# A wait for landing at each fourth scatter of rows, in three of eight half batches

## The chip, the cores and the metric

The kernel runs on one core of a Trainium2 chip. The metric is the device time of one execution in microseconds (us). The core has five engines with instruction queues of their own: TensorE (PE; its weight loads are PEld), VectorE (DVE), ScalarE (ACT), GpSimd (POOL) and SyncE (SP). They meet only through semaphores, which one side counts up and another waits on. Transfers between memory and the chip run on 16 DMA engines.

## The reference

The input `x` is 4 batches of 1024 tokens of 256 numbers. First comes a cross attention: the normed tokens are the queries, the keys and values come from the tokens and from a context of 77 rows, with 4 heads of 64; its output is added to `x`. Then a layer of 64 experts, of which each token takes 8, is added. What matters here is how tokens reach the experts:

```python
e = topk_idx.reshape(-1)                      # 4096 tokens x 8 experts
oh = jax.nn.one_hot(e, E, dtype=jnp.int32)
pos = jnp.take_along_axis(jnp.cumsum(oh, 0) - 1, e[:, None], 1)[:, 0]
valid = pos < CAP                             # CAP = 256 rows per expert
buf = jnp.zeros((E, CAP + 1, h), x.dtype).at[e, pos_c].set(x[token])[:, :CAP]
g = jnp.einsum('ech,ehi->eci', buf, w_gate)
```

Each expert takes its first 256 tokens in the order of the tokens; later ones are dropped. So the later a batch, the fewer of its rows are written at all.

## The kernel before

**Attention.** The 4 batches `b` are halved by queries (`x` is 0 or 1; 512 queries, four tiles `q` of 128 tokens), and each half is worked in two blocks `pr` (two heads each; in the last half, half of the queries each). A block is nine steps over the keys: `scores` on PE (L1278, L1280; in the last half L1270, L1273), the exponential on ACT (L1507, L1510), `values` on PE (L1302; in the last half L1297). In between PE makes the row maxima for a later block (L1222, L1235), which DVE reduces (L1637, L1657), and turns the queries with their maxima (`qb`, L1249). After a block ACT copies the sums out (L1524, L1527, L1528) and DVE divides (L1682, L1683).

**Routing.** After both blocks of a half come the output projection (PE L1314), the residual (DVE L1687), the second norm (ACT L1539, `rows`), the logits (PE L1321, L1327; ACT L1547, L1554), and the choice of 8 experts and a slot for each on DVE (L1707 to L1790). Then GpSimd writes the half's rows to `slot_rows` in memory, one indirect DMA for each tile `q` and rank `k`: 32 in a half, 128 rows of 321 numbers each, all by line L1069. Slots past an expert's 256 rows are out of bounds and are not written. A scatter adds 16 to the semaphore `scattered0` or `scattered1` (by `x`) when it has landed.

**Order.** The class `Plan` works out a fixed order for each engine's queue. On GpSimd the rows of halves (0,0) to (1,1) stand among the preparation of the next batch's keys, and of each pair the first waits for a given step of `values` (`paced`, L1067). From half (2,0) on, `paced` gives None; then GpSimd has nothing in its queue but scatters and two `residual` tasks, which add the bias to `xres` (L1134). The rows of half (3,0) are written in two parts of 16, with a `residual` between them; those of the last half, (3,1), in parts of 16, 8 and 8.

**Who waits for scatters.** The norm on ACT and the slot numbers on DVE wait for the same half of the batch before (`scattered{x}` at 512 b). SP waits for all scatters before it loads the experts' rows, and then the 64 experts run to the end of the kernel. SP also loads weights of the experts early, after block (2,1,1), after (3,0,1) and after (3,1,1).

Of the kernel before, what the change touches and what calls it, by code (L numbers as in the profile page):

```python
# [18 lines left out]
B, S, D = 4, 1024, 256  # L19
# [12 lines left out]
E, TOPK, G, TG, CAP = 64, 8, 8, 4, 256  # L32
# [67 lines left out]
HALF_SCATTERS = 16 * QT * TOPK  # L100
PHASE = 2 * NKT * PR
KEY_PACE = 4
ROOM = 1


LAST_MAXIMA = ((0, 12), (17, 29), (33, 50))
# [6 lines left out]
class Plan:  # L113
# [81 lines left out]

    def put(self, t, first, after=(), room=ROOM):


        first = max([first, self.newest.get(t[0], first)] + [self.at[k] + hop for k, hop in after])
        cost = COST[t[0]]  # L200

        def over(g):
            return max([0.0] + [self.load.get((e, g), 0.0) + c - SLOT for e, c in cost.items()])

        g = min(range(first, first + room + 1), key=over)
        self.slots.setdefault(g, []).append(t)
        for e, c in cost.items():
            self.load[(e, g)] = self.load.get((e, g), 0.0) + c
        self.at[t] = self.newest[t[0]] = g
        return g  # L210
# [329 lines left out]
    def paced(self, b, x, q, k):  # L540

        if (b, x) < (B - 2, 0):
            return NKT * PR * (2 * b + x + 2) + (TOPK * q + k) // 2

    def normed(self, at):
        b, pair = at // KEY_PAIRS, at % KEY_PAIRS
        return ("norm_q" if pair < KEY_PAIRS - 1 else "norm", b, pair, "pool")
# [151 lines left out]
def program(nc, a, out, slot_rows, sums, s, ctx):  # L699
# [122 lines left out]
    plan = Plan()  # L822
# [84 lines left out]
    with ExitStack() as inner, nc.Block() as block:  # L907
# [118 lines left out]
        def _(pool):  # L1026
# [33 lines left out]
            def scatter(b, x, q, k):  # L1060
                n = part_no[(b, x, q)]
                if k == 0:
                    pool.wait_ge(s["slots_made"], n + 1)
                    pool.wait_ge(s["rows_made"], n + 1)
                    pool.wait_ge(s["hn_made"], QT * (2 * b + x) + q + 1)
                    pool.wait_ge(s["filled"], 16 * FILLS)
                if plan.paced(b, x, q, k) and k % 2 == 0:  # L1067
                    pool.wait_ge(s["values_done"], plan.paced(b, x, q, k) + 1)
                pool.indirect_dma_start(  # L1069
                    out=slot_rows, out_offset=bass.IndirectOffsetOnAxis(ap=slot_idx[x][:, q, k:k + 1], axis=0),  # L1070
                    in_=rows[x][:, q, :], in_offset=None, bounds_check=E * CAP - 1,
                    oob_is_err=False).then_inc(s[f"scattered{x}"], 16)

            for t in plan.order["pool"]:
                kind = t[0]
                if kind == "norm":
                    b, pair = t[1:]
# [11 lines left out]
                elif kind == "split":  # L1089
                    b, j = t[1:]  # L1090
# [6 lines left out]
                elif kind == "norm_q":  # L1097
                    b, pair = t[1:]
# [6 lines left out]
                elif kind == "lo":  # L1105
                    b, pair = t[1:]
# [6 lines left out]
                elif kind == "ql":  # L1113
                    b, pair = t[1:]
                    at = KEY_PAIRS * b + pair
                    tiles = key_order(b)[2 * pair:2 * pair + 2]
                    x = tiles[0] // QT
                    pool.wait_ge(s["hi_made"], at + 1)
                    if b > x:

                        wait_full(pool, ("qb", b - 1 - x, x, PR - 1, 1))
                    for i in range(2):
                        mine = slice(PR * i, PR * (i + 1))
                        ins = pool.tensor_tensor(queries(b, x)[1][:, :, tiles[i] % QT, 0:DH].rearrange(
                            "p (g e) d -> p g e d", e=2), raw_pairs(at)[:, mine],
                            quarters[:, mine, 0:4:3, :].bitcast(F32), ALU.subtract)
                    ins.then_inc(s["ql_made"], 1)
                elif kind == "residual":
                    b, x = t[1:]
                    if (b, x) == (0, 0):  # L1130
                        pool.wait_ge(s["misc_in"], 16 * 4)
                    pool.wait_ge(s["xres_loaded"], 16 * (2 * b + x + 1))
                    for j in range(QT):
                        pool.tensor_tensor(xres[:, j, :], xres[:, j, :], bo[:], ALU.add  # L1134
                                           ).then_inc(s["xres_based"], 1)
                elif kind == "scat":
                    scatter(*t[1:])
# [730 lines left out]
```

## Time and profile before

| | |
|---|---|
| median of 3 runs | 1167.37 us (1163.96 to 1167.48) |
| the profiled execution | 1164.12 us, span 1162.3 us |
| granted TensorE clock, mean | 0.888 |
| busy | PE 77%, DVE 57%, POOL 53%, ACT 40% |
| rows of halves (0,0) to (1,1) written | 258 to 588 us |
| rows of (2,0), (2,1), (3,0), (3,1) written | 590 to 633, 671 to 716, 746 to 805, 817 to 867 us |
| experts | 868 us to the end |

The span is the time from the first to the last instruction; what lies around it is 1.8 us. Times in rows count from the start of the span. Busy is the time in which an engine works on something; instructions that only wait or issue are not counted. An idle time is put down to what ended it; "remote" or "another core or an unknown queue" stand where no recorded instruction ended shortly before the wait did, and "issue" where no wait is seen at all. The granted clock is a share of 2.4 GHz, so 0.5 is the lower of the two levels, 1.2 GHz.

### The profile page before, as it was taken

How to read it: one execution, taken by the hardware profiler on the slowest of the kernel's cores; microseconds unless marked ns; L12 is line 12 of the kernel's file. 1: busy time of each engine (PE TensorE's matmuls, PEld its weight loads, DVE VectorE, ACT ScalarE, POOL GpSimd, SP SyncE). 2: the span in 40 equal slices, each digit the busy share in tenths (PEclk: the TensorE clock that was granted, in tenths of full speed). 3: DMA queues.
4: the chain of work that ended last, by engine and by line, in shares of the span. 5: the costliest groups of instructions: out<-in, count | busy, mean ns of one | idle time of the engine just before them, and what ended most of it. 6: DMA issues, size and time to landing. Idle time of an engine off the chain costs nothing.

```text
span 1162.3 us, 13512 instructions
## 1 busy us (share of the span) xinstructions
PE 899.2 (77%) x3944; PEld 638.7 (55%) x3944; DVE 659.9 (57%) x1953; ACT 463.6 (40%) x931; POOL 616.3 (53%) x571
## 2 busy tenths in 40 slices
PE   2779999899999999989984975866109999888300
PEld 1445666556666656566542644755108888677200
DVE  4475657976888874978752645733623444333206
ACT  3834675645674546664530522322103333222000
POOL 4630323215866635755665073245555888888840
PEclk9969999989999999999985986967559999999755
DMA  7739601113222322101262102000618999888689
GB/s 262 257 100 386 233 4 54 38 31 105 80 73 76 125 68 88 60 12 68 77 221 76 37 28 88 27 22 9 221 64 242 310 309 182 155 161 146 72 240 383
DMA packets 85336, 150.79 MB, mean 130 GB/s; under 512 B 14089, under 2 KB 53049, under 8 KB 83215
## 3 DMA queue, kind: packets, MB, share of 16 engines
q1 hardware_dynamic: 54543, 112.32, 27.9%
q0 software_dynamic: 30720, 37.61, 16.3%
q8 instruction: 33, 0.54, 0.2%
q14 instruction: 40, 0.33, 0.1%
HBM read 69.19 MB, written 97.45 MB: 143 GB/s over the span
## 4 chain that ended last, share of the span: by engine, by line
PE 54%; DVE 12%; issue 12%; POOL 7%; ACT 5%; DMA 5%; another core or an unknown queue 4%; POOLq 0%; SPq 0%; DVEq 0%; ACTq 0%
PE ps_o L1302 16%; PE ps_u L1366 5%; PE ps_u L1222 5%; PE ps_s L1278 4%; PE ps_s L1280 4%; PE ps_u L1192 4%; POOL sum L1144 3%; PE ps_o L1297 2%; DVE mp L1637 2%; PE ps_u L1314 2%; PE ps_o L1375 2%; POOL out_rows L1144 2%; DMA out_rows<-again,row_ids 2%; DMA again<-out_rows 2%
## 5 line engine op out<-in xcount | busy, mean ns | idle before, releaser
L1069 POOL DMA_INDIRECT slot_rows<-rows,slot_idx x256 | 253.2, 989 | 236.1 <-issue 136.6
L1637 DVE TENSOR_REDUCE mp<-ps_u 128x1 f32<-128x512 f32 x256 | 165.3, 686 | 118.6 <-PE ps_u L1222 70.4
L1507 ACT ACTIVATE probs<-ps_s 128x512 f32<-128x512 f32 x256 | 139.9, 596 | 180.5 <-PE ps_s L1280 111.2
L1144 POOL DMA_INDIRECT sum<-again,row_ids x84 | 131.1, 1561 | 25.7 <-issue 23.5
L1302 PE MATMUL ps_o<-probs,pool 128*128 128x512 f32 (+1 forms) x288 | 137.6, 600 | 4.2 <-ACT den L1528 4.2
L1366 PE MATMUL ps_u<-again 128*128 128x256 f32 x512 | 123.0, 384 | 0.0
L1302 PE MATMUL ps_o<-probs,V 128*128 128x512 f32 (+1 forms) x216 | 106.7, 616 | 4.9 <-ACT probs L1510 3.2
L1280 PE MATMUL ps_s<-qbT,Kb 65*128 65x512 f32 (+1 forms) x252 | 102.6, 407 | 0.0
L1809 DVE TENSOR_SCALAR again<-ps_o,again 128x256 f32<-128x256 f32 x128 | 56.1, 479 | 78.4 <-DMA sum<-again,row_ids 51.5
L1366 PEld LDWEIGHTS ps_u<-again 128*128 128x128 f32 x512 | 93.5, 192 | 10.6 <-issue 0.3
L1144 POOL DMA_INDIRECT out_rows<-again,row_ids x44 | 68.8, 1564 | 28.0 <-DVE row_ids L1810 15.8
L1375 PE MATMUL ps_o<-again 128*128 128x256 f32 x256 | 67.3, 385 | 15.9 <-DVE again L1800 15.8
L1302 PEld LDWEIGHTS ps_o<-probs,pool 128*128 128x128 f32 (+1 forms) x288 | 53.0, 192 | 44.8 <-issue 27.7
L1561 ACT ACTIVATE again<-ps_s 128x512 f32<-128x512 f32 x64 | 38.2, 597 | 97.5 <-PE ps_s L1350 85.6
L1278 PE MATMUL ps_s<-Q,K 128*128 128x512 f32 x144 | 68.0, 472 | 5.9 <-ACT qbT L1490 5.3
L1222 PE MATMUL ps_u<-K,Q 128*128 128x512 f32 x128 | 59.6, 540 | 15.2 <-issue 8.2
L1800 DVE TENSOR_TENSOR again<-again,ps_u 128x256 f32<-128x256 f32 x64 | 26.7, 418 | 75.0 <-ACT again L1567 66.1
L1084 POOL TENSOR_TENSOR pool<-pool,rs_y 128x1024 f32<-128x1024 f32 (+1 forms) x20 | 33.0, 1652 | 64.6 <-DVEq L1632 64.5
L1095 POOL CAST lnS<-lnT 128x256 fp32r<-128x256 f32 x24 | 10.1, 420 | 106.9 <-ACT lnT L1427 106.9
L1192 PE MATMUL ps_u<-wqkv_hi,lnS 128*128 128x512 f32 (+1 forms) x192 | 62.4, 379 | 1.0 <-POOL lnS L1096 0.7
L1375 PEld LDWEIGHTS ps_o<-again 128*128 128x128 f32 x256 | 47.4, 190 | 27.8 <-DVE again L1800 22.0
L1302 PEld LDWEIGHTS ps_o<-probs,V 128*128 128x128 f32 (+1 forms) x216 | 40.8, 196 | 37.3 <-issue 20.5
(201 smaller groups left out, 1765.7 us busy)
## 6 DMA issues: line engine op xcount, KB each, us to landing
again<-in_wexp SPq DMA_DIRECT2D x64, 384.0 KB
slot_rows<-rows SPq DMA_DIRECT2D x2, 10272.0 KB, 34.9
again<-slot_rows SPq DMA_DIRECT2D x64, 321.0 KB
sum<-rows SPq DMA_DIRECT2D x2, 4352.0 KB, 27.8
again<-sum SPq DMA_DIRECT2D x8, 1024.0 KB, 11.5
Kb<-K SPq DMA_DIRECT2D x16, 275.5 KB
pool<-in_x SPq DMA_DIRECT2D x4, 1024.0 KB, 5.3
xres<-in_x SPq DMA_DIRECT2D x8, 512.0 KB
```

The source lines that it names most:

```text
L1069: pool.indirect_dma_start(out=slot_rows, out_offset=bass.IndirectOffsetOnAxis(ap=slot_idx[x][:, q, k:k + 1], axis=0), in_=rows[x][:, q, :] ...
L1144: pool.indirect_dma_start(out=(out, *sums)[e % PLANES], out_offset=bass.IndirectOffsetOnAxis(ap=row_ids[:, e % RING, t:t + 1], axis=0), in ...
L1192: i = pe.matmul(dst, lnS[:, at % 2, rows_part, c, :], wqkv[w_part][:, c, mine], start=(c == 0 and n == 0), stop=(c == 1 and n == 2))
L1222: pe.matmul(bank((*t, i))[:, :], queries(b, x)[0][:, 2 * pr + i, tile * P:(tile + 1) * P], K[b % 2][:, 2 * pr + i, half * 512:(half + 1) * ...
L1278: pe.matmul(dst, K[b % 2][:, h, kt * P:kt * P + rk], queries(b, x)[0][:, h, :], start=True, stop=False)
L1280: pe.matmul(dst, Kb[:, h, kt * P:kt * P + rk], qbT[block_no[(b, x, pr)] % 2][:, hh, :], start=False, stop=True).then_inc(s["scores_full"], 1)
L1302: i = pe.matmul(ps_o[:, hh, :], V[b % 2][0:rk, pr, kt, DH * hh:DH * hh + P], probs[0:rk, n % NPR, hh, :], start=(kt == 0), stop=(kt == NKT ...
L1366: i = pe.matmul(ps_g[:, e % 2, which, :], w_at[e % W_BUFS][:, o:o + I], xT[e % 2][:, k, :], start=(k == 0), stop=(k == 1))
L1375: i = pe.matmul(ps_y[:, e % 2, t, :], hid[e % 2][:, t * P:(t + 1) * P], w_at[e % W_BUFS][:, 4 * I:4 * I + D], start=True, stop=True)
L1507: act.activation(probs[:, n % NPR, hh, :], ps_s[:, u % NSC, :], ACT.Exp).then_inc(s["probs_made"], 1)
L1637: v.tensor_reduce(mp[:, i, tile, half:half + 1], bank((*t, i))[:, :], AX.X, ALU.max).then_inc(s["emptied_vec"], 1)
L1809: v.tensor_scalar(y_out[r][:, t, :], ps_y[:, e % 2, t, :], xr[r][:, t, D + 1 + e:D + 2 + e], None, ALU.mult)
```

## The change

In halves (2,0), (2,1) and (3,0), GpSimd waits ahead of scatter number 4, 8, 12, ... 28 of the half, until the semaphore says that all scatters of this half so far have landed: seven waits in a half, 21 in all. The last half, (3,1), and the four paced halves are as before. No instruction changes its place on any engine.

```diff
+GROUP = 4
...
+    def grouped(self, b, x):
+
+        return (B - 2, 0) <= (b, x) < (B - 1, 1) and self.paced(b, x, 0, 0) is None
...
                 if plan.paced(b, x, q, k) and k % 2 == 0:
                     pool.wait_ge(s["values_done"], plan.paced(b, x, q, k) + 1)
+                before = TOPK * q + k
+                if plan.grouped(b, x) and before and before % GROUP == 0:
+                    pool.wait_ge(s[f"scattered{x}"], HALF_SCATTERS * b + 16 * before)
                 pool.indirect_dma_start(
```

On GpSimd, around the start of the rows of half (2,0), before; L1069 is a scatter, L1134 the bias added to `xres`, the words in brackets the semaphores that a row waits for:

```order
L1069 DMA slot_rows<-rows,slot_idx 16384x321 [waits values_done]
L1069 DMA slot_rows<-rows,slot_idx 16384x321
L1069 DMA slot_rows<-rows,slot_idx 16384x321 [waits hn_made,filled,rows_made,slots_made]
L1069 DMA slot_rows<-rows,slot_idx 16384x321 x7
L1134 TENSOR_TENSOR xres<-xres,bo_s 128x256 [waits xres_loaded]
```

The third and fourth row, one tile's eight scatters, stand four times ahead of L1134. The same place now, where the lines are L1077 and L1142:

```order
L1077 DMA slot_rows<-rows,slot_idx 16384x321 [waits hn_made,filled,rows_made,slots_made]
L1077 DMA slot_rows<-rows,slot_idx 16384x321 x3
L1077 DMA slot_rows<-rows,slot_idx 16384x321 [waits scattered0]
L1077 DMA slot_rows<-rows,slot_idx 16384x321 [waits filled,hn_made,scattered0,rows_made,slots_made]
L1142 TENSOR_TENSOR xres<-xres,bo_s 128x256 [waits xres_loaded]
```

The scatters stand where they stood, in groups of four (each fourth with a wait, then three without); the waits for `scattered0` are in the middle of a tile and at the start of the next.

## Rows read from the trace of the kernel before

**Rows 1.** Busy time by stretch: start:end, length, busy (instructions) by engine, granted clock, DMA.

```profile
604.80:633.20 28.40, 9.59 (x16) 4.46 (x16) 3.22 (x6) 1.79 (x3) 20.16 (x21) 0.61 0.42 154
633.20:684.00 50.80, 49.55 (x186) 31.43 (x187) 35.46 (x115) 21.78 (x44) 12.80 (x15) 0.95 0.10 31
684.00:713.60 29.60, 8.89 (x24) 3.78 (x22) 6.33 (x9) 3.73 (x6) 19.69 (x21) 0.59 0.28 93
713.60:750.50 36.90, 36.55 (x204) 31.81 (x204) 28.29 (x99) 13.15 (x27) 5.49 (x6) 0.96 0.07 23
750.50:770.50 20.00, 5.74 (x29) 4.22 (x30) 6.14 (x21) 5.72 (x12) 15.01 (x17) 0.60 0.12 34
770.50:787.90 17.40, 17.40 (x96) 16.03 (x97) 11.14 (x49) 6.73 (x12) 3.65 (x4) 0.88 0.03 8
787.90:804.90 17.00, 8.64 (x42) 7.42 (x41) 3.11 (x17) 3.99 (x10) 11.70 (x13) 0.72 0.04 7
```

**Rows 2.** Timeline, 697 to 709 us: start, length, engine, line [idle before <-what ended it].

```profile
697.38 0.80 PE L1222 MATMUL ps_u<-K,Q1b 128*128 128x512 f32 x1 [3.17 <-DVE mp L1637]
...
707.89 0.69 DVE L1637 TENSOR_REDUCE mp<-ps_u 128x1 f32<-128x512 f32 x1 [9.86 <-remote]
...
708.73 1.07 PE L1235 MATMUL ps_u<-K,Q1b 64*128 64x78 f32 x8 [10.55 <-issue]
```

**Rows 3.** Busy time by stretch, halves (1,1) in part and (2,0).

```profile
562.00:588.20 26.20, 25.10 (x94) 14.52 (x92) 23.52 (x77) 10.57 (x19) 15.78 (x16) 1.00 0.22 65
590.00:633.00 43.00, 21.87 (x49) 11.87 (x48) 8.97 (x14) 8.22 (x14) 31.54 (x32) 0.66 0.58 198
```

**Rows 4.** Timeline of GpSimd within the scatters of (2,1).

```profile
699.45 0.98 POOL L1069 DMA_INDIRECT slot_rows<-rows,slot_idx  x1 [0.30 <-issue]
```

**Rows 5.** The chain of waits at the last scatter: start, time to its landing.

```profile
866.18 2.13 DMA slot_rows<-rows,slot_idx
```

**Rows 6.** Timeline of a paced scatter and the `values` step that it waits for.

```profile
540.58 1.88 PE L1302 MATMUL ps_o<-probs,pool 128*128 128x512 f32 x4
...
543.34 0.98 POOL L1069 DMA_INDIRECT slot_rows<-rows,slot_idx  x1 [2.21 <-PE ps_o L1302]
```

**Rows 7.** DMA of 520 to 590 us (32 scatters): packets of their queue.

```profile
q0 software_dynamic: 1536, 2.61, 10.8%
```

**Rows 8.** DMA of 590 to 600 us: packets of the scatters' queue, and their issues.

```profile
q0 software_dynamic: 204, 0.45, 14.3%
...
slot_rows<-rows,slot_idx POOLq DMA_INDIRECT x8
```

**Rows 9.** Timeline of GpSimd: a pause, first scatters of parts, a bias task.

```profile
627.91 0.98 POOL L1069 DMA_INDIRECT slot_rows<-rows,slot_idx  x1 [2.02 <-issue]
...
670.94 1.00 POOL L1069 DMA_INDIRECT slot_rows<-rows,slot_idx  x1 [18.70 <-issue]
...
746.05 0.98 POOL L1069 DMA_INDIRECT slot_rows<-rows,slot_idx  x1 [30.19 <-DVE rows L1790]
...
766.41 2.76 POOL L1134 TENSOR_TENSOR xres<-xres,bo_s 128x256 f32<-128x256 f32 x4
783.33 1.00 POOL L1069 DMA_INDIRECT slot_rows<-rows,slot_idx  x1 [14.15 <-issue]
...
817.26 0.98 POOL L1069 DMA_INDIRECT slot_rows<-rows,slot_idx  x1 [11.93 <-issue]
...
842.83 0.98 POOL L1069 DMA_INDIRECT slot_rows<-rows,slot_idx  x1 [5.20 <-issue]
...
855.48 0.98 POOL L1069 DMA_INDIRECT slot_rows<-rows,slot_idx  x1 [2.64 <-issue]
```

**Rows 10.** Timeline of ACT and PE after the pause that ended at 627.91.

```profile
628.44 0.60 ACT L1507 ACTIVATE probs<-ps_s 128x512 f32<-128x512 f32 x1 [4.24 <-remote]
...
633.19 1.22 PE L1314 MATMUL ps_u<-wo_s,oT 128*128 128x256 f32 x2 [9.00 <-DVE xres L1687]
```

**Rows 11.** Timeline of ACT after the pause that ended at 800.48.

```profile
800.61 0.38 ACT L1547 ACTIVATE hnT<-ps_u 128x256 f32<-128x256 f32 x1 [4.18 <-remote]
```

## The prediction

> **What bounds the kernel now.** I read the busy time by stretch first. Between the unpaced bursts of scatters PE is the bound: busy 49.55 of 50.80 us, 36.55 of 36.90, 17.40 of 17.40. During them it stands: 9.59 of 28.40, 8.89 of 29.60, 5.74 of 20.00 and 8.64 of 17.00 us [rows 1]. These four stretches, one in half (2,0), one in (2,1), two in (3,0), last 95.0 us and hold 32.86 us of matmuls: 62.1 us of idle PE (18.8, 20.7, 14.3 and 8.4).
>
> What stops PE there? The timeline shows no engine at work that PE waits for. PE's own results come late: a matmul of L1222 ends at 697.38 + 0.80 = 698.18, DVE has been idle for 9.86 us when it reduces that tile at 707.89 ("remote": nothing recorded released it), and PE's next matmul, L1235, comes after 10.55 us put down to "issue" [rows 2]. So DVE, ACT and PE wait in a circle for word of matmuls that are over. I call this the freeze. GpSimd meanwhile issues a scatter each 0.98 + 0.30 = 1.29 us (with rounding) [rows 4].
>
> Is it the scatters, or something that lies beside them? The paced half (1,1) is the comparison. From 562 to 588 us GpSimd issues 16 scatters in 26.2 us, one in 1.64, and PE is busy for 25.10 of them at granted clock 1.00. Half (2,0) issues 32 in 43.0 us with PE busy for 21.87 [rows 3]. The scatters are the same; the spacing isn't. In the first of the four stretches the freeze begins at 604.8, some 11 scatters after 590; in the second at 684.0, 10 after 670.94; but in the third at 750.5, four after 746.05 [rows 1, 3, 9]. So what builds up takes about 10 scatters in two cases and about 4 in one.
>
> **The change part by part.** Removed: nothing. Moved: nothing; each queue holds its instructions in the old order. Added: 21 waits of GpSimd.
>
> *What a wait costs GpSimd.* The last scatter of the kernel lands 2.13 us after its issue begins [rows 5]. A paced scatter starts 0.88 us after the matmul that releases it has ended (540.58 + 1.88 = 542.46 to 543.34) [rows 6]. Four scatters and a wait thus take 3 x 1.29 + 2.13 + 0.88 = 6.9 us instead of 4 x 1.29 = 5.2, one scatter in 1.7 us, as in the paced half. Beside heavy weight loads landing is later. A scatter has 1536 / 32 = 48 packets [rows 7]; from 590 to 600 us eight were issued but only 204 / 48 = 4.25 had been moved [rows 8], so a scatter was behind by 3.75 x 1.29 = 4.8 us. For the three waits up to about 615 I take 9.1 us a group, which is 3 x 1.29 + 4.8 + the rest of the 0.88, rounded; the end from the other side is 6.9. Behind the waits GpSimd's queue holds scatters and the bias tasks (2.76 us, [rows 9]) alone. Those who wait for GpSimd there are ACT's norm and DVE's slot numbers of the same half one batch later, and SP's load of the experts' rows.
>
> *GpSimd's chain if the freeze is gone.* (2,0): from 590, 3 x 9.1 + 4 x 6.9 + 4.9 for the last four, and one pause of about 2 us as at 627.91 (627.91 - 2.02, [rows 9]), ends at about 651 instead of 633. The bias ends at 654. (2,1): its rows were ready by 670.94, less the 18.8 that PE gains, 652; so it starts at 654 and takes 7 x 6.9 + 4.9 + up to 5, to 709 to 712. (3,0), first part: ready 746.05 - 39.5 = 706.5, starts at about 711, 3 x 6.9 + 4.9 = 25.6, ends at 737, bias 740; second part (ready 783.33 - 53.8 = 729.5) 740 to 767, with a pause. (3,1) would be ready at 817.26 - 57 = 760 and starts at about 768. It has no new waits: 16 x 1.29 to 789; the next 8 were ready at 842.83, now 786, so they run to 799; the last 8 at 855.48, now 798.5, and end their issue at 799 + (866.18 + 1.29 - 855.48) = 811; landing at 812 instead of 868.3. So GpSimd trails by up to 8 us before the last half, and gives nearly all of it back inside it, where it used to wait for rows. GpSimd's chain gives 54 to 56 us [rows 5, 9].
>
> *PE's chain.* The idle of 62.1 us goes, except what ends of blocks cost in any case (wait for the copy of the sums, the division, the projection). The nearest row for this is the paced half, which has such an end and loses 26.2 - 25.1 = 1.1 us [rows 3]; four ends at 1.1 to 1.5 leave 5, a gain of 57. One thing can add to it: the 32.86 us of matmuls ran at a granted clock between 0.59 and 0.72, the stretches between at 0.88 to 0.96 [rows 1]; at 0.95 instead of about 0.62 they would be 32.86 x 0.35 = 11 shorter, which gives 68. I leave this out of the sum, since the clock fell after PE had stood and need not have set the length of a matmul there; it makes the low end.
>
> *What is late next.* From (3,1)'s rows on, everything is as before and moves forward as a whole; the experts from 868 to the end are untouched. The sum takes the smaller of the two chains: 54. On the profiled execution that is 1164.12 - 54 = 1110; it lies 3.25 us below the median, so 1113 by the median.
>
> *A rule that speaks against the change.* The rows show scatters issued early and nobody waiting for their landing. The Trainium skill (DMA: Bandwidth & Descriptors, section Rules for kernel authors) says to issue a DMA early and to wait for its semaphore late. By that rule the 21 waits would only lose 21 x 1.7 = 36 us of overlap on GpSimd. The stretches of rows 1 are what I hold against it: early issue costs PE more there.
>
> **The rivals.**
>
> *A cure in part.* Four scatters already filled what fills up in the third stretch [rows 1, 9], and a pause of 6.9 - 5.2 + 0.30 = 2.0 us may not empty it. The traces show such pauses: after 2.02 us at 627.91 ACT got one result (628.44) and PE still had no matmul until 633.19, while the pause that ended at 800.48 released ACT at 800.61 [rows 9 to 11]. If each group still freezes PE for part of its time, I take half of the forecast's gain, 25 us, between 12 and 42: 1142, 1125 to 1155. Against it: the paced half has the same mean spacing and no freeze.
>
> *The freeze lasts as long as scatters are under way.* Then a pause of 2 us frees nothing, as at 627.91, and each burst is longer: (2,0) by 651 - 633 = 18, (2,1) by 10, (3,0) by 2 x 5, together 38 us, of which PE catches some in the pauses. 25 to 38 us more give 1192 to 1205, slower. This decides it: whether the results of PE come through within the 2.0 us between a landing and the next issue. The pause at 627.91 speaks for it, the one at 800.48 and the paced half against it.
>
> *The scatters don't hold PE.* Something else in these stretches might, such as SP's early loads of weights; though (3,0) is frozen at a DMA share of 0.12 and 0.04 [rows 1]. Then PE stays as it is and the waits are hidden: (2,0) would end at 651, ahead of 670.94; (2,1) at 726, ahead of 746.05; (3,0) at 772 and, second part with its bias done at 775, at 810, ahead of 817.26. 1167, no change. The Trainium skill has a rule by which it would come out so: SBUF — State Buffer, section SBUF: two separate sides, says that engine ports and DMA ports are apart and that PE never waits on anyone there. The four stretches don't agree with it at face value, but nothing in the trace says through what a scatter reaches PE.
>
> That the change does nothing at all I exclude: a scatter lands after 2.13 us and the next is issued after 1.29 [rows 4, 5], so every wait has something to wait for.
>
> **How the numbers follow.** Forecast 0.60: 1113, with 1098 (the clock's 11 us and the 4 us of ends) to 1121. In part 0.20: 1142. No change 0.08: 1167. Slower 0.12: 1199. To hold 8 in 10 the range takes the forecast and the partial case, 1098 to 1155, and leaves out 0.20. Both first cases are faster by over 0.3% (3.5 us, about what a measurement of this kernel can tell from no change): 0.80 faster, 0.08 the same, 0.12 slower.
>
> **What would show it.** Forecast right: PE busy for over nine tenths of the stretches in which (2,0), (2,1) and (3,0) are written, no matmul whose reader starts more than 2 us after its end; GpSimd with one gap of 2 to 2.5 us after each four scatters (4 to 5 in the first three groups); first scatter of (3,1) at 760 to 770, last landing at 810 to 815. In part: the gaps are there, but DVE and ACT still wait 2 to 6 us for finished matmuls, group by group. Slower: PE idle through whole bursts that have become 54 us long. No change: bursts longer, PE's stretches as before. I would be wrong in the size if landing took much more than 2.13 us under load, since GpSimd's chain, not PE's, sets the gain: one us more in each of 21 waits, of which the last half takes back only a few, costs nearly 20 us.

## The result

| | before | after |
|---|---|---|
| median | 1166.59 us (1158.89 to 1167.73) | 1115.65 us (1111.76 to 1120.65) |
| the profiled execution's span | 1162.3 us | 1114.5 us |
| granted TensorE clock, mean | 0.888 | 0.899 |
| busy PE | 899.2 us | 895.4 us |
| first scatter of (2,0), (3,1); last scatter | 590.06, 817.26, 866.18 us | 593.31, 770.91, 819.04 us |

The ratio of after to before is 0.9576, 95% interval 0.9552 to 0.9599: 4.2% faster, 1115.65 us where 1113 was forecast and 1098 to 1155 was the range. The span is 47.8 us shorter where the sum said 54.

The chain of waits on the page of the profile after, by engine:

```profile
PE 54%; DVE 15%; issue 10%; DMA 8%; POOL 6%; ACT 5%; POOLq 0%; another core or an unknown queue 0%; SPq 0%; DVEq 0%; ACTq 0%
```

Before, "another core or an unknown queue" had 4% of it and "issue" 12%. The 4%, waits whose end no recorded instruction explained, are gone, "issue" has 10%, and DVE has a larger share (15% after 12%).

Busy time of the profile after, from the first scatter of (2,0) to that of (2,1), on to the first of each part of (3,0), of (3,1), and to the last; it answers to [rows 1]:

```profile
593.30:658.30 65.00, 61.14 (x228) 38.97 (x228) 44.51 (x128) 29.11 (x57) 35.02 (x36) 0.95 0.44 148
658.30:716.30 58.00, 50.70 (x258) 41.10 (x256) 40.26 (x130) 23.04 (x46) 31.73 (x32) 0.88 0.23 77
716.30:744.40 28.10, 22.32 (x116) 19.97 (x116) 10.90 (x45) 8.12 (x15) 18.53 (x20) 0.86 0.05 11
744.40:770.90 26.50, 17.04 (x64) 13.59 (x64) 16.50 (x70) 7.12 (x14) 15.76 (x16) 0.63 0.04 10
770.90:819.10 48.20, 4.02 (x17) 2.62 (x16) 17.35 (x102) 2.41 (x6) 30.58 (x32) 0.54 0.43 156
```

(Columns as in [rows 1]: PE, its weight loads, DVE, ACT, GpSimd, then granted clock and DMA.) In the first four stretches PE idles 3.9, 7.3, 5.8 and 9.5 us, 26.4 of 177.6 us. Before, the four frozen stretches alone, 95.0 us in all, held 62.1 us of idle.

GpSimd's timeline after: the first scatters of two groups beside weight loads, one whole group without, and the bias task between the two parts of (3,0); it answers to [rows 4, 9]:

```profile
603.84 0.98 POOL L1077 DMA_INDIRECT slot_rows<-rows,slot_idx  x1 [5.68 <-DMA slot_rows<-rows,slot_idx]
...
614.33 0.98 POOL L1077 DMA_INDIRECT slot_rows<-rows,slot_idx  x1 [5.64 <-DMA slot_rows<-rows,slot_idx]
...
682.23 0.98 POOL L1077 DMA_INDIRECT slot_rows<-rows,slot_idx  x1 [1.93 <-DMA slot_rows<-rows,slot_idx]
...
686.10 0.98 POOL L1077 DMA_INDIRECT slot_rows<-rows,slot_idx  x1 [0.30 <-issue]
...
689.08 0.98 POOL L1077 DMA_INDIRECT slot_rows<-rows,slot_idx  x1 [1.99 <-DMA slot_rows<-rows,slot_idx]
...
741.51 2.77 POOL L1142 TENSOR_TENSOR xres<-xres,bo_s 128x256 f32<-128x256 f32 x4
```

A group takes 689.08 - 682.23 = 6.85 us (forecast 6.9), with a gap of 1.93 to 1.99 us ahead of it. Beside the weight loads the gap is 5.68 us, and a group took 614.33 - 603.84 = 10.5 us.

Of the signs that the prediction named, some missed. PE is busy for 94% of the time in which (2,0) is written, but for 87%, 79% and 64% in (2,1) and the two parts of (3,0). One result of PE in these halves still came over 2 us late:

```profile
710.95 0.98 POOL L1077 DMA_INDIRECT slot_rows<-rows,slot_idx  x1 [2.69 <-issue]
...
716.31 0.98 POOL L1077 DMA_INDIRECT slot_rows<-rows,slot_idx  x1 [0.30 <-issue]
...
722.53 0.60 ACT L1515 ACTIVATE probs<-ps_s 128x512 f32<-128x512 f32 x1 [2.23 <-remote]
```

The last four scatters of (2,1), from 710.95, and the first four of (3,0), from 716.31, have no wait between them, since the first scatter of a half has none; they make a run of eight, and the late result stands at its end. The first scatter of (3,1), at 770.91, missed its sign by a us (760 to 770 forecast), and the last landing came at 819.04 + 2.13 = 821 us (810 to 815 forecast). From the first scatter of (2,0) to the first of (3,1) GpSimd needs 770.91 - 593.31 = 177.6 us; the forecast had 768 - 590 = 178.

Two things went otherwise. The first is a wait that the prediction hadn't named. The timeline after, of DVE and twice of PE, with the first scatter of (3,1):

```profile
731.70 1.89 PE L1322 MATMUL ps_u<-wo_s,oT 128*128 128x256 f32 x8
...
742.36 0.42 DVE L1695 TENSOR_TENSOR xres<-xres,ps_u 128x256 f32<-128x256 f32 x1 [12.50 <-POOL xres L1142]
...
748.20 1.15 PE L1329 MATMUL ps_u<-ident,rows 128*128 128x128 f32 x4 [9.23 <-ACT rows L1547]
...
770.91 0.98 POOL L1077 DMA_INDIRECT slot_rows<-rows,slot_idx  x1 [0.30 <-issue]
...
775.99 0.20 DVE L1715 TENSOR_SCALAR sc<-th 128x64 f32<-128x64 f32 x1 [1.62 <-ACT th L1562]
...
794.73 0.15 DVE L1798 COPY rows<-token_id 128x1 f32<-128x1 f32 x1
...
799.50 0.20 DVE L1715 TENSOR_SCALAR sc<-th 128x64 f32<-128x64 f32 x1 [3.38 <-ACT th L1562]
...
807.17 0.15 DVE L1798 COPY rows<-token_id 128x1 f32<-128x1 f32 x1
```

At 742.36 DVE starts the residual of (3,1) after 12.50 us of idle. It waited for the bias that GpSimd adds to `xres`, and GpSimd reaches that task only behind the four groups of the first part of (3,0). PE's projection, the other thing that the residual needs, ended at 731.70 + 1.89 = 733.59, so the last 8.8 of the 12.50 us are the bias's. After the residual come the norm and, at 748.20, PE's turning of the rows, for which PE has stood 9.23 us.

The second thing stands in the last half. From the scores of the third tile (775.99) to its rows (794.73 + 0.15) DVE takes 18.9 us, for the fourth tile, with the same instructions, 7.8 us (799.50 to 807.32). The third tile's steps run beside an unbroken stream of scatters, in the half that the change leaves alone. The stream is 20 long: the 16 of (3,1) follow the last four of (3,0) without a gap (0.30 us ahead of 770.91). So the third tile's scatters start at 795.71 and not at 786, and the last half takes 48.1 us from the start of its first scatter to the start of its last, 49.4 with the last one's 1.29, where the sum had 43.

### The profile page after: what moved, and what is told of

It reads as the page before. It is cut to its first block, busy times and chain, and to the rows that moved or that the text cites. A ratio compares the mean times of both kernels' runs of the same rounds, so it can differ in the third digit from the quotient of the medians.

```text
span 1114.5 us, 13512 instructions
## 1 busy us (share of the span) xinstructions
PE 895.4 (80%) x3944; PEld 641.4 (58%) x3944; DVE 659.7 (59%) x1953; ACT 463.4 (42%) x931; POOL 616.6 (55%) x571
## 4 chain that ended last, share of the span: by engine, by line
PE 54%; DVE 15%; issue 10%; DMA 8%; POOL 6%; ACT 5%; POOLq 0%; another core or an unknown queue 0%; SPq 0%; DVEq 0%; ACTq 0%
PE ps_o L1310 17%; PE ps_s L1286 5%; PE ps_u L1230 4%; PE ps_s L1288 4%; PE ps_u L1200 4%; PE ps_u L1374 4%; DMA sum<-again,row_ids 3%; DMA out_rows<-again,row_ids 3%; POOL sum L1152 3%; PE ps_u L1322 2%; POOL out_rows L1152 2%; DVE mp L1645 2%; PE ps_o L1383 2%; PE ps_u L1207 2%; PE ps_u L1218 2%
## 5 line engine op out<-in xcount | busy, mean ns | idle before, releaser
L1077 POOL DMA_INDIRECT slot_rows<-rows,slot_idx x256 | 253.7, 991 | 201.9 <-issue 91.3
L1310 PE MATMUL ps_o<-probs,V 128*128 128x512 f32 (+1 forms) x216 | 103.1, 600 | 1.7 <-issue 1.1
```

What stands on the lines that cost most here:

```text
L1077: pool.indirect_dma_start(out=slot_rows, out_offset=bass.IndirectOffsetOnAxis(ap=slot_idx[x][:, q, k:k + 1], axis=0), in_=rows[x][:, q, :] ...
L1310: i = pe.matmul(ps_o[:, hh, :], V[b % 2][0:rk, pr, kt, DH * hh:DH * hh + P], probs[0:rk, n % NPR, hh, :], start=(kt == 0), stop=(kt == NKT ...
```

## The experiments

Two theories stood at the start. **Landing**: what holds PE is scatters that haven't landed, and the wait cures since it empties them. **Stream**: what holds PE's words is an unbroken stream of issues by GpSimd, and any break lets them through, landed or not. Each time stands as a ratio to the kernel before, run beside it; before had 1157 to 1160 us in these runs. "Late words" are results of an engine that reach their reader over 0.5 us after the instruction has ended; the trace records each count of a semaphore with its time, so such a word can be seen apart from its reader.

**A break without a wait.**

```diff
-                    pool.wait_ge(s[f"scattered{x}"], HALF_SCATTERS * b + 16 * before)
+                    for _ in range(2):
+                        link(pool.memset(lnS[:].bitcast(F32), 0.0))
```

> In place of each of the 21 waits for landing, GpSimd clears a dead tile twice (two clears of 128x1024 numbers, some 1.9 us together); nothing waits for a scatter. Stream theory (PE's words are held up by an unbroken stream of issues, and any break of about 2 us lets them through): as the changed kernel or a few us faster, 1108 to 1120, PE busy for over nine tenths of (2,1). Landing theory (it is the scatters not yet landed that hold PE, and the wait cures because it empties them): in (2,0), where weight loads make landing late, the break empties nothing, so PE stands there for up to 19 us as before and the time is 1125 to 1140. Slow-GpSimd theory (the break must be idle, since GpSimd's own work holds PE too): no cure, 1160 to 1200.

Measured: ratio 0.9693 (0.9664 to 0.9721), 1122 us, which lies between the ranges of the two theories (up to 1120, and from 1125), so that the trace has to decide. GpSimd's timeline in (2,1):

```profile
659.20 0.99 POOL L1078 DMA_INDIRECT slot_rows<-rows,slot_idx  x1 [0.30 <-issue]
660.16 2.00 POOL L1077 MEMSET lnS<- 128x1024 f32 x2
662.94 0.98 POOL L1078 DMA_INDIRECT slot_rows<-rows,slot_idx  x1 [0.78 <-POOL lnS L1077]
```

The break is 662.94 - 660.19 = 2.75 us long, GpSimd works through most of it, and no scatter is waited for. Late words of PE remain at a few places only: up to 1.0 us behind groups of four, and up to 2.3 us in the run of eight between (2,1) and (3,0). (2,0), where the landing theory wanted 19 us back, is cured as with the change: counted from its start, the work that stands at 647 us in the kernel before comes 29 us earlier here, and 27 in the changed kernel. So landing isn't needed, nor is idleness of GpSimd.

**The wait without a break.** Two semaphores take turns group by group, and each wait is for the group before the last:

```diff
-                if plan.grouped(b, x) and before and before % GROUP == 0:
-                    pool.wait_ge(s[f"scattered{x}"], HALF_SCATTERS * b + 16 * before)
+                group = before // GROUP
+                mine = ("scattered", "odd")[group % 2]
+                if plan.grouped(b, x) and before % GROUP == 0 and group >= 2:
+                    pool.wait_ge(s[f"{mine}{x}"], HALF_SCATTERS * b // 2 + 16 * GROUP * (group // 2))
...
-                    oob_is_err=False).then_inc(s[f"scattered{x}"], 16)
+                    oob_is_err=False).then_inc(s[f"{mine}{x}"], 16)
```

> The same waits, but each for the group before the last one, so that up to eight scatters may be on their way (two semaphores take turns, group by group). Stream theory: four scatters take 5.2 us to issue and the older ones have landed by then wherever landing takes 2 to 4 us, so there are no breaks in (2,1) and (3,0) and the freeze is back there: 20.7 + 14.3 + 8.4 us of idle PE return, 1145 to 1167. Landing theory: never more than eight are under way, fewer than the ten after which the freeze began in (2,0) and (2,1): these two stay cured, only (3,0) may freeze, 1116 to 1140.

Measured: 1.0037 (1.0014 to 1.0060), 1163.5 us: all the gain is gone. Busy time in the stretches of [rows 1]:

```profile
604.80:633.20 28.40, 9.54 (x33) 5.76 (x32) 4.74 (x10) 1.20 (x2) 20.71 (x21) 0.79 0.43 158
684.00:713.60 29.60, 8.18 (x25) 4.12 (x23) 5.08 (x7) 3.74 (x6) 20.95 (x22) 0.65 0.30 95
```

PE is busy for 9.54 and 8.18 us, as before the change (9.59, 8.89). By the waits, never more than eight scatters were under way. The landing theory falls: the change works by its breaks, which are a by-product of the wait. Even (2,0) froze, beside its weight loads: the group before the last had landed in time there too, but for one gap of 0.73 us behind the eighth scatter.

**Scatters that write nothing.**

```diff
-                    in_=rows[x][:, q, :], in_offset=None, bounds_check=E * CAP - 1,
+                    in_=rows[x][:, q, :], in_offset=None,
+                    bounds_check=0 if (B - 2, 0) <= (b, x) < (B - 1, 1) else E * CAP - 1,
```

> The kernel before, without any wait, but with all rows of halves (2,0), (2,1) and (3,0) past the bound, so that these scatters write next to nothing (their tokens' expert outputs are missing). Stream theory, in the form that GpSimd's issuing holds PE: the freeze stays as it was, 1150 to 1170. Data theory, that the rows on their way through the DMA engines and into memory hold PE: no freeze, 1100 to 1120.

Measured: 0.9987 (0.9969 to 1.0005), 1157.3 us. Busy time in four stretches of its bursts, and the scatters' DMA queue from 665 to 705 us:

```profile
678.00:707.00 29.00, 12.21 (x38) 6.82 (x36) 7.58 (x13) 3.63 (x6) 20.77 (x22) 0.66 0.26 82
744.00:766.00 22.00, 8.70 (x42) 6.71 (x41) 12.55 (x51) 5.87 (x12) 16.65 (x18) 0.61 0.13 38
```

```profile
q0 software_dynamic: 1387, 0.02, 2.2%
```

This kernel leaves the rows of three halves out of its result. 30 scatters moved 0.02 MB, and PE still idles 16.8 of 29.0 and 13.3 of 22.0 us. It isn't the rows on their way, nor the memory that they are written to. What is left is GpSimd's issuing and what goes with it: the 30 scatters still sent 1387 packets, 46 each, of a few bytes, and no run parts these from the issuing. The rule that the prediction weighed as a rival, from the Trainium skill (SBUF — State Buffer, section SBUF: two separate sides), is that transfers and engines don't wait for each other at the memory. This run agrees with it as far as the data goes.

**Groups of eight.** `GROUP = 8`, nine waits.

```diff
-GROUP = 4
+GROUP = 8
```

> Wait at each eighth scatter instead of each fourth (nine waits). If the freeze needs about ten scatters in (2,0) and (2,1) and about four in (3,0): the first two are cured and GpSimd loses less there (3 waits instead of 7 each), (3,0) freezes in the second half of each group, for up to half of its 22.7 us: 1115 to 1130. If any run of more than four freezes PE: 1130 to 1150. If the freeze began only after ten everywhere: 1100 to 1115.

Measured: 0.9569 (0.9539 to 0.9600), 1109.6 us. That is the range that was given for a freeze which begins only after ten scatters, but the reason given isn't what the trace shows: at the end of a group words turn late. GpSimd's timeline of one group, its first and last scatter and the first of the next, and the timeline beside its end:

```profile
678.95 0.98 POOL L1077 DMA_INDIRECT slot_rows<-rows,slot_idx  x1 [5.04 <-DMA slot_rows<-rows,slot_idx]
...
687.98 0.98 POOL L1077 DMA_INDIRECT slot_rows<-rows,slot_idx  x1 [0.30 <-issue]
691.15 0.98 POOL L1077 DMA_INDIRECT slot_rows<-rows,slot_idx  x1 [2.19 <-issue]
```

```profile
687.57 0.60 ACT L1515 ACTIVATE probs<-ps_s 128x512 f32<-128x512 f32 x1 [2.79 <-remote]
...
690.49 1.29 DVE L1645 TENSOR_REDUCE mp<-ps_u 128x1 f32<-128x512 f32 x2 [2.76 <-remote]
```

ACT had waited 2.79 us, DVE 2.76, "remote" both. The latest word of PE was 3.6 us late, and after each gap of about 2 us all are in time again. So the late words are there, but they cost less than the twelve waits fewer save: the bias of (3,1) comes early enough that DVE waits for PE's projection and not for it.

**The changed kernel again**, unedited, as a mark for the next three.

> The changed kernel once more, so that the next three stand beside it on one chip. Ratio to before 0.955 to 0.960. In the last half, DVE's words late by 5 to 12 us in sum between the third tile's choice of experts and its slots.

Measured: 0.9658 (0.9634 to 0.9682), 1117.5 us; before had 1157.2 there. The ratio is outside the 0.955 to 0.960 expected. The changed kernel's time is that of the first comparison within 2 us; it is the kernel before that was 9 us faster here. So the gain is 40 to 51 us by occasion. Why the kernel before moved and the changed one didn't is not settled. The last half went another way than in the first profile: the third tile's rows were done in time, after 9.8 us, so 28 scatters followed each other without a break, and it was the fourth tile that DVE needed 17.3 us for (790.14 to 807.44). From its first scatter to its last the half took 51.0 us. DVE's slowness belongs to the stream and not to a tile.

**Breaks in the last half too.**

```diff
-                if plan.grouped(b, x) and before and before % GROUP == 0:
+                if (plan.grouped(b, x) or ((b, x) == (B - 1, 1) and before <= 16)) and before and before % GROUP == 0:
```

> The changed kernel, with waits also ahead of scatters 4, 8, 12 and 16 of the last half (3,1). In the changed kernel DVE took 18.9 us there from the scores of the third tile to its rows, and 7.9 us for the fourth, when the stream of 20 scatters was over. If the unbroken stream holds up DVE's words too, breaks bring the third tile's rows some 8 to 11 us earlier, while GpSimd loses 4 x 1.7 = 6.8 us ahead of it: 1 to 5 us faster than the changed kernel. If DVE's slowness there is its own, the waits only lengthen GpSimd's chain: 4 to 7 us slower.

Measured: 0.9693 (0.9668 to 0.9719), 1121.5 us, 4 us slower than the changed kernel beside it. Its DVE and GpSimd in the last half:

```profile
770.76 0.20 DVE L1715 TENSOR_SCALAR sc<-th 128x64 f32<-128x64 f32 x1 [1.63 <-ACT th L1562]
...
778.30 0.15 DVE L1798 COPY rows<-token_id 128x1 f32<-128x1 f32 x1
```

```profile
776.52 0.98 POOL L1077 DMA_INDIRECT slot_rows<-rows,slot_idx  x1 [5.98 <-DMA slot_rows<-rows,slot_idx]
...
786.69 0.98 POOL L1077 DMA_INDIRECT slot_rows<-rows,slot_idx  x1 [5.32 <-DMA slot_rows<-rows,slot_idx]
```

The mechanism is as the stream theory has it, though the time is in the range of the other: the third tile takes 7.7 us instead of 18.9, so DVE's words are held by the stream as well. But the waits cost more than I had put: 5.98 and 5.32 us. SP's weight loads run there, as in the first groups of (2,0). It is the price of waiting for landing, not of breaking, that loses.

**Groups of eight in both.**

```diff
-GROUP = 4
+GROUP = 8
...
-                if plan.grouped(b, x) and before and before % GROUP == 0:
+                if (plan.grouped(b, x) or ((b, x) == (B - 1, 1) and before <= 16)) and before and before % GROUP == 0:
```

> Waits at each eighth scatter in the three halves, and ahead of scatters 8 and 16 of the last half. With the stream theory: groups of eight lose little to late words (the run with groups of eight had at most 3.5 us at a place), GpSimd saves 12 waits of 1.7 us there, and in the last half it loses only 3.4 us while the third tile's rows come 5 to 11 us earlier: 4 to 10 us faster than the changed kernel. Otherwise 0 to 4 us slower than the run with groups of eight alone, that is as the changed kernel.

Measured: 0.9580 (0.9554 to 0.9606), 1109.9 us: 7.6 us faster than the changed kernel beside it, as foreseen, but no better than groups of eight without the last half (0.9569). The third tile's steps take 7.9 us there, and the two waits 5.56 and 4.85 us: what DVE gains the waits take.

**The paced half set free.**

```diff
-                if plan.paced(b, x, q, k) and k % 2 == 0:
+                if plan.paced(b, x, q, k) and (b, x) != (B - 3, 1) and k % 2 == 0:
```

> The changed kernel, with the paced half (1,1) set free: its scatters no longer wait for steps of values, and have no groups. Instructions stand in the same order, some GpSimd work between the first 16 scatters, none between the last 20. Stream theory: the half that was clean in both kernels now freezes PE, most in the last 20 scatters: 10 to 25 us slower than the changed kernel. If the late words belong to the late halves (weight loads, what PE does there), nothing freezes in (1,1): within 3 us of the changed kernel.

Measured: 0.9655 (0.9627 to 0.9684), as the changed kernel: the expected 10 to 25 us are missing. ACT and DVE in (1,1):

```profile
577.11 1.09 ACT L1515 ACTIVATE probs<-ps_s 128x512 f32<-128x512 f32 x2 [5.10 <-remote]
577.19 1.29 DVE L1645 TENSOR_REDUCE mp<-ps_u 128x1 f32<-128x512 f32 x2 [5.58 <-remote]
```

The clean half does freeze: 12 scatters into its stream words of PE come up to 4 us late, and ACT has waited 5.10 us, DVE 5.58. But the stream ends there after these 12 (GpSimd pauses 2.20 us before 577.48, and has only four left), so that PE idles 3.1 of 17.5 us, and its work behind that stands 3 us later than in the changed kernel; later halves, which differ by their landing waits, hid this. The theory's mechanism held; my size took (2,1)'s 28 in a row for it.

**Short even breaks.**

```diff
-                if plan.grouped(b, x) and before and before % GROUP == 0:
-                    pool.wait_ge(s[f"scattered{x}"], HALF_SCATTERS * b + 16 * before)
+                if plan.grouped(b, x) and before:
+                    link(pool.memset(lnS[:, 0, 0, 0:2].bitcast(F32), 0.0))
```

> No wait for landing; in the three halves GpSimd clears two numbers of a dead tile after every scatter and waits for its own clear, so that a scatter comes each 1.8 to 1.9 us (break of 0.8 to 0.9 us) and no break is as long as 2 us. Rate theory (late words pile up when scatters come at 1.29 us and drain when they come more slowly, in whatever way): cured, 1108 to 1122. Break theory (a word of PE needs one long break, about 2 us): freeze as before, and GpSimd slower besides, 1150 to 1180.

Measured: 0.9793 (0.9744 to 0.9841), 1136.5 us, between the two. No word of PE is late in any of the three halves, so no long break is needed. The time is lost at GpSimd: the clear was of 256 numbers in each partition and not of the two that its expectation names, a scatter came each 2.09 us, and the bias of (3,1) was late. DVE and GpSimd there:

```profile
760.25 2.76 POOL L1142 TENSOR_TENSOR xres<-xres,bo_s 128x256 f32<-128x256 f32 x4
761.09 0.42 DVE L1695 TENSOR_TENSOR xres<-xres,ps_u 128x256 f32<-128x256 f32 x1 [33.93 <-POOL xres L1142]
```

DVE stood 33.93 us ahead of the residual, against 12.50 in the changed kernel; PE's projection for it had ended at 730.63, so 30.5 us of this are the bias's.

**A short break at each fourth.**

```diff
-                    pool.wait_ge(s[f"scattered{x}"], HALF_SCATTERS * b + 16 * before)
+                    link(pool.memset(lnS[:, 0, 0, 0:2].bitcast(F32), 0.0))
```

> The same short clear, but ahead of each fourth scatter only: a break of 0.8 to 0.9 us in four, one scatter in 1.43 us in the mean, GpSimd's chain 12 us shorter than in the changed kernel. Rate theory: between the 1.29 that freezes and the 1.73 that doesn't, so a part of the freeze, 1115 to 1145. Any break resets: 1100 to 1115. Only a long break resets: 1145 to 1165.

Measured: 0.9452 (0.9403 to 0.9501), 1097.4 us: the fastest of all. GpSimd's timeline and the busy time in (2,0) and (2,1):

```profile
591.34 0.98 POOL L1077 DMA_INDIRECT slot_rows<-rows,slot_idx  x1 [2.15 <-issue]
...
595.21 0.98 POOL L1077 DMA_INDIRECT slot_rows<-rows,slot_idx  x1 [0.30 <-issue]
596.17 0.34 POOL L1076 MEMSET lnS<- 128x256 f32 x1
597.30 0.98 POOL L1077 DMA_INDIRECT slot_rows<-rows,slot_idx  x1 [0.78 <-POOL lnS L1076]
...
722.18 2.88 POOL L1142 TENSOR_TENSOR xres<-xres,bo_s 128x256 f32<-128x256 f32 x4
```

```profile
591.30:638.00 46.70, 42.53 (x166) 27.74 (x166) 31.20 (x99) 23.03 (x46) 32.97 (x38) 0.96 0.61 206
645.00:692.00 47.00, 43.22 (x202) 32.42 (x201) 33.96 (x88) 17.75 (x34) 32.99 (x38) 0.96 0.21 72
```

The break from the end of one scatter (596.19) to the start of the next (597.30) is 1.11 us, 0.81 more than without, 0.34 of it the clear (of 256 numbers here too). It is enough: no late word of PE in the three halves. PE idles 4.2 of 46.7 and 3.8 of 47.0 us. And GpSimd's chain is short enough that the bias of (3,1) stands at 722.18 and DVE waits for its own PE, not for it. Rate or run length? Four scatters take (597.30 - 591.34) = 5.96 us here, 1.49 each; in groups of eight, without weight loads, (691.15 - 678.95) / 8 = 1.53 each. The slower of the two had late words, the faster none. So what counts is the length of the unbroken run, not the mean rate.

**Groups of two, and of sixteen.** `GROUP = 2` and `GROUP = 16`.

```diff
-GROUP = 4
+GROUP = 2
```

> Wait at each second scatter (45 waits): two scatters in 1.29 + 2.13 + 0.88 = 4.3 us, so 32 in 69 us instead of 55. PE has no late words at all, as in the changed kernel; GpSimd's chain is the bound and (3,1) starts 25 to 35 us later, of which the last half gives little back: 1130 to 1150. If PE, not GpSimd, bounds the changed kernel: 1112 to 1122.

Measured: 0.9980 (0.9957 to 1.0004), 1156.4 us; no late word of PE, and nothing gained:

```profile
778.67 2.77 POOL L1142 TENSOR_TENSOR xres<-xres,bo_s 128x256 f32<-128x256 f32 x4
779.52 0.42 DVE L1695 TENSOR_TENSOR xres<-xres,ps_u 128x256 f32<-128x256 f32 x1 [47.67 <-POOL xres L1142]
```

GpSimd's chain takes it all: the bias of (3,1) comes at 778.67 and DVE stands 47.67 us ahead of the residual, 44 of them behind the end of PE's projection. That was the direction foreseen; the size was above the range, as several waits beside weight loads took over 5 us.

```diff
-GROUP = 4
+GROUP = 16
```

> Wait at the 16th scatter alone (one in a half; in (3,0) it stands at the start of the second part, after a bias task, and does nothing): two streams of 16 in (2,0) and (2,1). Words turn late after 10 to 12 scatters there, so 4 to 6 scatters of each stream, some 5 to 8 us, freeze PE, four times; (3,0) is as in the kernel before (22.7 us idle). 62.1 - 4 x 6.5 - 22.7 = 13 us gained, less the waits' 4: 1140 to 1155.

Measured: 0.9822 (0.9773 to 0.9871), 1140.5 us, at the edge of the forecast. In (2,0), ACT in the gap behind the first sixteen:

```profile
615.53 1.08 ACT L1515 ACTIVATE probs<-ps_s 128x512 f32<-128x512 f32 x2 [10.03 <-remote]
```

It had waited 10.03 us. Words were up to 7.8 us late behind sixteen scatters, and 8.7 behind the twelve of (3,0)'s second part; runs of 28 in the kernel before had up to 18.

## Why the prediction came out as it did

**That a freeze exists, and what it is worth.** Right up to the last half. I set each matmul after against the same one before, and count from the start of (2,0): by the work that stood at 635 us before PE is 25.8 us ahead, by 714 us 46.9, by 770 us 56.9, by 801 us 55.0. The sum had 57 for PE's chain. Of the fourth cure (8.4 us of idle) nothing is left: the wait for the bias (8.8 us) took it.

**What a wait costs GpSimd.** Right without weight loads (6.85 for 6.9 us). Beside them two groups took 10.5 us and the third 6.9, together 27.9 where three at 9.1 were put; the 9.1 don't follow from their terms, which add up to 3 x 1.29 + 4.8 + 0.88 = 9.55. One group of (2,1) met weight loads too (a gap of 5.43 us), for which the sum had a reserve of 5 us in that half. The chain to the last half: 177.6 for 178 us.

**The last half.** This is the term that was mis-sized. It was put at 43 us from the first scatter to the end of the last one's issue, because the third tile's rows would be ready 57 us earlier; they came 47.1 us earlier (842.83 to 795.71), and the half took 49.4 us. DVE's words were held there by the stream of scatters, which the change leaves in place; the broken stream of the run with breaks in the last half had the same steps done in 7.7 us. Before the change DVE took 841.85 + 0.15 - 827.59 = 14.4 us for them, in this timeline of the kernel before:

```profile
827.59 0.23 DVE L1707 TENSOR_SCALAR sc<-th 128x64 f32<-128x64 f32 x1 [1.62 <-ACT th L1554]
...
841.85 0.15 DVE L1790 COPY rows<-token_id 128x1 f32<-128x1 f32 x1
```

So the trace of before had the hint, and the prediction took nothing from it. The 18.9 us after are 4.5 more than that. In the kernel before the stream beside the third tile was 16 scatters long; the faster chain brought it up against the last four of (3,0), which made it 20. That the longer stream is the reason for the 4.5 us is a reading that no run tests by itself. By the forecast's own times the last landing was to come 868.3 - 812 = 56.3 us earlier, and the last scatter came 47.1 earlier. The last half has 6.4 of the 9.2 us between them; the later start, next, has the rest.

**The early part.** Another 3 us are not the change's: in the profiled execution after, (2,0) begins 3.25 us later than before, and 2.7 of the difference arose in the first 51 us of the kernel. In the profiles of the other runs it begins between 585.3 and 593.3 us, whatever the edit.

**Who waits for GpSimd.** The prediction named ACT's norm, DVE's slot numbers and SP. It left out the bias task as a thing that DVE's residual waits for, though it counted its 2.76 us. It cost 8.8 us, and the runs in groups of two (44 us) and with even breaks (30.5 us) show that it is what makes a longer GpSimd chain dear.

**The clock.** The 11 us that it might have given back stayed out of the sum, rightly: PE's busy time fell by 3.8 us in all.

**The reason behind.** The prediction spoke of something that builds up and is emptied, and used the landing only as the length of a pause. The deciding point was put rightly (whether words come through in the break), but the pause needn't be 2 us: 1.1 do. And of the paced half it took the spacing, one scatter in 1.64 us, for the cause of its clean words, where the runs show that the length of a run counts. The trace of before could have said so: the half's longest runs are four scatters, one of them with a break of no more than this behind it, on GpSimd:

```profile
573.61 0.99 POOL L1069 DMA_INDIRECT slot_rows<-rows,slot_idx  x1 [0.31 <-issue]
575.72 0.98 POOL L1069 DMA_INDIRECT slot_rows<-rows,slot_idx  x1 [1.12 <-issue]
```

**The rivals.** A cure in part, the freeze lasting while scatters are under way, and PE held by something else: none came. One of the reasons against the change was weaker than it looked: the pause at 627.91 [rows 9, 10], after which PE still waited, came behind 28 scatters in a row, not four. The other was the rule from the Trainium skill (DMA: Bandwidth & Descriptors, section Rules for kernel authors) to issue early and wait late. The runs agree with it only in that short breaks without a wait for landing beat breaks by waiting, 0.9452 to 0.9576 and 0.9658; long breaks without one (0.9693) didn't, and issuing early without breaks is the slow kernel.

**What stays open.** Through what a run of issues on GpSimd holds up the words of PE and DVE: the runs leave out landing, the data and idleness, and keep the number of issues without a break. It doesn't hold every engine: from 590 to 770 us of the kernel before, 29 of PE's 151 recorded counts came over 0.5 us after any matmul that they could count had ended, up to 17.9 us, and none of ACT's 78 came late (0.01 us at most). The ends of matmuls in a profile are modelled, so for PE a late word can't be told from a matmul that itself finishes late; for DVE, whose ends aren't, it is the word. Why the third burst of before froze after some four scatters wasn't tried; words over 0.5 us late begin 6 to 16 us into the bursts of that kernel, so that it may be no more than when a result was due. A short break in the last half, which should give DVE its words without the 5 to 6 us of the landing waits, wasn't tried either.

## What to carry to other kernels

Where an engine's timeline shows waits for work that has long ended ("remote", "issue"), look for what another engine was issuing at the same time, and compare with a stretch that issues the same in shorter runs. Indirect scatters from GpSimd in a row are such a thing: a break of about 1 us at each fourth kept PE's results in time, cost GpSimd 0.8 us, and needed no wait for landing. A break has to stand at the seams too: two groups of four that met at the border of two halves made a run of eight. Before adding waits to a queue, follow each task that stands behind them to who waits for it; here the small bias task set the price.

## What the runs showed of the hardware

An unbroken run of GpSimd's scatters, each 1.29 us, delays the semaphore words of PE: by at most 1.0 us in runs of four, up to 3.6 us in runs of eight, up to 8.9 in runs of twelve and sixteen, up to 18 in runs of 28. DVE's words came up to 1.8 us late in runs of 20, and up to 3.2 in one of 28; as DVE's steps wait for each other, this adds up to 11 us in a tile. ACT's words weren't delayed (0.01 us). The delay is there when the scatters write 0.02 MB as well as when they write all their rows. A break of 1.11 us between two scatters, 0.34 of which GpSimd works, keeps it away where it stands behind each four; behind 28 in a row a pause of 2.02 us didn't end it at once, and PE had no matmul for another 5 us [rows 9, 10]. A landing that is waited for mostly opened a gap of 1.9 to 2.2 us without, and of 4 to 6 us beside, heavy weight loads.
